# Layer of graph attention, linear attention and eight experts: expert results scattered with accumulation onto the residual in memory, and small stages reordered

### What does this kernel compute?

```python
# x (6250, 256) f32; D = 256, 8 experts, hidden 1024, top 2
xn = _layernorm(x)
x = x + gnn(xn, ...) + mix(xn, ...)          # graph attention and linear attention
# mix ends in: out = rmsnorm(out @ w_out + b_out, g_out); return out + xn
u = _layernorm(x)
logits = u @ Wr + br
top_p, top_idx = top_k(softmax(logits), 2)
weights = top_p / top_p.sum(-1)
n = _layernorm(u)                             # then gain and bias of each expert
h = gelu((n * ln_g[e] + ln_b[e]) @ W1[e] + b1[e])
y = h @ W2[e] + b2[e]
out = x + sum over the two chosen experts of weights * y
```

### Which lines change?

- Every row scattered to in_slots carries two more numbers, the token's number plus one and its weight (row of 258 instead of 256 floats). The dispatch uses four buffers, and ScalarE makes the second copy of each row.
- X is stored to a scratch tensor, sums, during the routing. In the expert loop VectorE takes the tags out of the loaded group, multiplies the group's result by the weights (two operations on 128x256), and GpSimd issues two indirect scatters of 128 rows each that add to the rows of sums. Empty slots are sent to spare rows. The adds of one group are waited for before the next are issued.
- The combine stage is replaced by two copies from sums to the output, on two queues.
- The bias of the mixing's output is folded into its weights (the scaled queries of each head sum to one times a factor), and the router's bias is added when its product is copied out; both had been products with a row of ones.
- In the mixing loop the transpose and the copy of the next tile's queries are issued ahead of this tile's product and its copies.
- The two series of 49 bn_stats are no longer waited for one by one.

```diff
@@ -555,7 +555,7 @@
...
-                (bout[0:1, :], v["mix_bout"].rearrange("(a c) -> a c", a=1)),
+                (bout, v["mix_bout"].rearrange("(a c) -> a c", a=1).to_broadcast([P, D])),
@@ -619,12 +619,16 @@
...
+            def keep_q(t, u):
+                act.wait_ge(S["q_t"], t + 1)
+                if not isinstance(t, int) or t > 1:
+                    act.wait_ge(S["mixed"], t - 1)
+                act.activation(qt[:, u, :], ps_t[u][:, 0, :], ACT.Copy).then_inc(S["q_t_kept"], 1)
+
             def mix_tile(i, u):
                 t = i * 2 + u
-                act.wait_ge(S["q_t"], t + 1)
-                if not isinstance(i, int) or i > 0:
-                    act.wait_ge(S["mixed"], t - 1)
-                act.activation(qt[:, u, :], ps_t[u][:, 0, :], ACT.Copy).then_inc(S["q_t_kept"], 1)
+                if not isinstance(t, int) or t + 1 < NT:
+                    keep_q(t + 1, 1 - u)
                 act.wait_ge(S["mixed"], t + 1)
...
+            keep_q(0, 0)
@@ -645,11 +650,10 @@
...
-            with dve.Fori(0, NT) as t:
-                c.turn(t, 1)
-                c.link(dve.bn_stats(stats[:, bass.ds(t, 1), :].rearrange("p a c -> p (a c)"), X[:, bass.ds(t, 1), :].rearrange("p a c -> p (a c)")))
-            c.done(NT)
             c.straight()
+            for t in range(NT):
+                last = c.tick(dve.bn_stats(stats[:, t, :], X[:, t, :]))
+            c.need(last)
@@ -762,7 +766,7 @@
...
-            c.publish(dve.tensor_copy(wc, ps_m[:, 0:D]), S["wc_kept"], 1)
+            c.publish(dve.scalar_tensor_tensor(wc, bout, 1.0 / MH, ps_m[:, 0:D], ALU.mult, ALU.add), S["wc_kept"], 1)
@@ -853,21 +857,26 @@
...
+            def turn_q(t, u):
+                if not isinstance(t, int) or t > 1:
+                    pe.wait_ge(S["q_t_kept"], t - 1)
+                pe.wait_ge(S["q_scaled"], t + 1)
+                pe.transpose(ps_t[u][:, 0, :], qs[:, u, :], ident[:]).then_inc(S["q_t"], 1)
+
             def mix_tile(i, u):
                 t = i * 2 + u
+                if not isinstance(t, int) or t + 1 < NT:
+                    turn_q(t + 1, 1 - u)
                 if not isinstance(i, int) or i > 0:
-                    pe.wait_ge(S["q_t_kept"], t - 1)
                     pe.wait_ge(S["mix_kept"], t - 1)
-                pe.wait_ge(S["q_scaled"], t + 1)
-                pe.transpose(ps_t[u][:, 0, :], qs[:, u, :], ident[:]).then_inc(S["q_t"], 1)
                 pe.wait_ge(S["q_t_kept"], t + 1)
-                pe.matmul(ps_g[u][:, 0:D], qt[:, u, :], wc, start=True, stop=False)
-                pe.matmul(ps_g[u][:, 0:D], ones[0:1, :], bout[0:1, :], start=False, stop=True).then_inc(S["mixed"], 1)
+                pe.matmul(ps_g[u][:, 0:D], qt[:, u, :], wc, start=True, stop=True).then_inc(S["mixed"], 1)
 
...
+            turn_q(0, 0)
@@ -1254,8 +1263,9 @@
...
-    in_slots = nc.dram_tensor("in_slots", [EG * SG, D], FP32).ap()
-    out_slots = nc.dram_tensor("out_slots", [EG * SG, D], FP32).ap()
+    W = D + 2
+    in_slots = nc.dram_tensor("in_slots", [EG * SG, W], FP32).ap()
+    sums = nc.dram_tensor("sums", [NT * P + SG, D], FP32).ap()
@@ -1301,7 +1313,7 @@
...
-                sp.dma_start(br_sb[:], br.rearrange("(a e) -> a e", a=1)).then_inc(ld, 16)
+                sp.dma_start(br_sb[:], br.rearrange("(a e) -> a e", a=1).to_broadcast([P, NE])).then_inc(ld, 16)
@@ -1315,7 +1327,10 @@
...
-                sp.wait_ge(S["slots_cleared"], n)
+                sp.dma_start(sums[NT * P:NT * P + SG, :].rearrange("(p t) c -> p t c", p=P), zero[:, 0:ST, 0:D]).then_inc(S["slots_cleared"], 16)
+                for t0 in range(0, NT, 7):
+                    sp.dma_start(sums[t0 * P:(t0 + 7) * P, :].rearrange("(t p) c -> p t c", p=P), X[:, t0:t0 + 7, :]).then_inc(S["slots_cleared"], 16)
+                sp.wait_ge(S["slots_cleared"], n + 16 * (1 + NT // 7))
...
+                pool.iota(tokens[:], pattern=[[P, NT]], base=1, channel_multiplier=1, allow_small_or_imprecise_dtypes=True)
+                pool.iota(nobody[:], pattern=[[P, ST]], base=NT * P + 1, channel_multiplier=1, allow_small_or_imprecise_dtypes=True)
@@ -1365,18 +1382,19 @@
...
-                with dve.Fori(0, NT) as t:
-                    c.turn(t, 1)
-                    c.link(dve.bn_stats(stats[:, bass.ds(t, 1), :].rearrange("p a c -> p (a c)"), X[:, bass.ds(t, 1), :].rearrange("p a c -> p (a c)")))
-                c.done(NT)
                 c.straight()
+                for t in range(NT):
+                    last = c.tick(dve.bn_stats(stats[:, t, :], X[:, t, :]))
+                c.need(last)
...
+                dve.wait_ge(S["f_loaded"], 96)
+
                 def keep_logits(t, u):
                     dve.wait_ge(S["logits_done"], t + 1)
-                    dve.tensor_scalar(prob[:, bass.ds(t, 1), :].rearrange("p a c -> p (a c)"), ps_l[u][:, 0:NE], 1.0, None, ALU.mult).then_inc(S["logits_kept"], 1)
+                    dve.tensor_tensor(prob[:, bass.ds(t, 1), :].rearrange("p a c -> p (a c)"), ps_l[u][:, 0:NE], br_sb[:], ALU.add).then_inc(S["logits_kept"], 1)
@@ -1478,8 +1496,8 @@
...
                     for k in range(KC):
-                        pe.matmul(ps_l[u][:, 0:NE], ut[:, u, k, :], wr_sb[:, k, :], start=(k == 0), stop=False)
-                    pe.matmul(ps_l[u][:, 0:NE], ones[0:1, :], br_sb[:], start=False, stop=True).then_inc(S["logits_done"], 1)
+                        ins = pe.matmul(ps_l[u][:, 0:NE], ut[:, u, k, :], wr_sb[:, k, :], start=(k == 0), stop=(k == KC - 1))
+                    ins.then_inc(S["logits_done"], 1)
@@ -1494,49 +1512,61 @@
...
+            DB = 4
+            u_tile = sb(s2, "d_u", [P, DB, D])
+            v_tile = sb(s2, "d_v", [P, DB, 2, W])
+            slot_tile = sb(s2, "d_slot", [P, DB, 2], I32)
...
-                    t = i * 2 + u
+                    t = i * DB + u
                     tt = bass.ds(t, 1)
-                    if not isinstance(i, int) or i > 0:
-                        dve.wait_ge(S["d_ready"], t - 1)
                     dve.tensor_scalar(u_tile[:, u, :], X[:, tt, :].rearrange("p a c -> p (a c)"), mean1[:, tt], rstd1[:, tt],
                                       ALU.subtract, ALU.mult).then_inc(S["d_normed"], 1)
                     if not isinstance(i, int) or i > 0:
                         dve.wait_ge(S[f"dispatched{u}"], i * 32)
                     dve.tensor_scalar(slot_tile[:, u, :], slot_of[:, tt, :].rearrange("p a c -> p (a c)"), 1.0, None, ALU.mult)
                     dve.wait_ge(S["d_normed"], t + 1)
-                    dve.tensor_scalar(v_tile[:, u, :], u_tile[:, u, :], mean2[:, tt], rstd2[:, tt], ALU.subtract, ALU.mult).then_inc(S["d_ready"], 1)
...
+                    dve.tensor_scalar(v_tile[:, u, 0, 0:D], u_tile[:, u, :], mean2[:, tt], rstd2[:, tt], ALU.subtract, ALU.mult).then_inc(S["d_ready"], 1)
+                    dve.tensor_scalar(v_tile[:, u, :, D:D + 1].rearrange("p n a -> p (n a)"), tokens[:, tt].broadcast_to([P, 2]), 1.0, None, ALU.mult)
+                    dve.tensor_scalar(v_tile[:, u, :, D + 1:W].rearrange("p n a -> p (n a)"), weight[:, tt, :].rearrange("p a c -> p (a c)"), 1.0, None, ALU.mult).then_inc(S["d_tagged"], 1)
...
+            @block.scalar
+            def _(act):
+                def tile(i, u):
+                    act.wait_ge(S["d_ready"], i * DB + u + 1)
+                    act.activation(v_tile[:, u, 1, 0:D], v_tile[:, u, 0, 0:D], ACT.Copy).then_inc(S["d_doubled"], 1)
...
             @block.gpsimd
             def _(pool):
                 def tile(i, u):
-                    pool.wait_ge(S["d_ready"], i * 2 + u + 1)
+                    pool.wait_ge(S["d_tagged"], i * DB + u + 1)
                     pool.sem_inc(waits_passed, 1)
                     for n in range(2):
-                        pool.indirect_dma_start(in_slots, bass.IndirectOffsetOnAxis(slot_tile[:, u, n:n + 1], 0), v_tile[:, u, :],
+                        if n:
+                            pool.wait_ge(S["d_doubled"], i * DB + u + 1)
+                            pool.sem_inc(waits_passed, 1)
+                        pool.indirect_dma_start(in_slots, bass.IndirectOffsetOnAxis(slot_tile[:, u, n:n + 1], 0), v_tile[:, u, n, :],
                                                 None).then_inc(S[f"dispatched{u}"], 16)
@@ -1557,9 +1587,12 @@
...
-            slot_in = carve([2, ST, D], "u j c", u=2, j=ST)
+            slot_in = carve([2, ST, W], "u j c", u=2, j=ST)
             slot_out = carve([2, ST, D], "u j c", u=2, j=ST)
 
+            token_i = sb(s2, "token_i", [P, 2, ST], I32)
+            nobody_f = sb(s2, "nobody_f", [P, ST])
+            slot_weight = sb(s2, "slot_weight", [P, 2, ST])
@@ -1602,6 +1634,7 @@
...
                     wait(sp, "x_turned", g - 1)
+                    wait(sp, "tags_kept", g - 1)
@@ -1622,11 +1655,14 @@
                 def put_out(i, u):
                     g = i * 2 + u
                     wait(pool, "out_kept", g + 1)
```

(131 more changed lines are left out.)

### What does the profiler show before the change?

One profiled execution on the slowest core, in us unless ns is written; L12 is line 12 of the kernel. 1 busy time (PEld: TensorE's weight loads), 2 busy tenths in 40 slices (PEclk: granted clock), 3 DMA queues, 4 the chain that ended last, 5 costly groups with the idle time before them and its releaser, 6 DMA issues. The chain is left out here.

```text
span 4766.8 us, 70409 instructions
## 1 busy us (share of the span) xinstructions
PE 2630.3 (55%) x15239; PEld 2054.5 (43%) x15239; DVE 3132.1 (66%) x7822; ACT 1928.3 (40%) x5940; POOL 2014.3 (42%) x2078
## 2 busy tenths in 40 slices
PE   0011067571466666666666666666652409999970
PEld 0011034330344444444444444444442409999970
DVE  7988777404566666666666666666656538888863
ACT  3000022220355555555555555555540107777750
POOL 0000000000677777777777777777740250000017
PEclk9965588555688877887778887778875559999995
DMA  2000000000445444445444444445473036666644
GB/s 68 0 0 0 10 25 28 2 0 0 148 132 132 130 130 132 133 132 132 128 133 133 133 132 130 130 132 132 133 79 133 30 114 206 211 214 220 210 148 149
DMA packets 249706, 520.33 MB, mean 109 GB/s; under 512 B 57729, under 2 KB 149302, under 8 KB 248000
## 3 DMA queue, kind: packets, MB, share of 16 engines
q0 software_dynamic: 100672, 281.18, 23.0%
q1 hardware_dynamic: 140254, 230.98, 14.7%
q10 hardware_dynamic: 8738, 7.71, 0.5%
HBM read 458.94 MB, written 59.85 MB: 109 GB/s over the span
## 5 line engine op out<-in xcount | busy, mean ns | idle before, releaser
L1041 POOL DMA_INDIRECT rows<-table,indices x1808 | 1764.0, 976 | 576.4 <-issue 543.7
L1242 PE MATMUL ps_sum<-rows,keys 128*128 128x265 f32 x3616 | 1098.2, 455 | 252.8 <-ACT rows L1069 248.3
L1242 PEld LDWEIGHTS ps_sum<-rows,keys 128*128 128x128 f32 x3616 | 772.4, 225 | 489.3 <-ACT rows L1069 216.2
L1069 ACT ACTIVATE rows<-rows 128x64 f32<-128x64 f32 x3616 | 908.2, 338 | 0.0
L909 POOL MEMSET acc<- 128x12740 f32 x1 | 10.7, 10714 | 1174.7 <-POOLq L477 1174.7
L1104 DVE TENSOR_TENSOR_SCAN ps_hr<-lane_breaks,ps_hr 16x512 f32<-16x512 f32 x113 | 137.5, 1217 | 492.8 <-PE ps_hr L1218 492.8
L1163 DVE SCALAR_TENSOR_TENSOR acc<-acc,scale,part 128x65 f32 x1808 | 398.4, 282 | 66.4 <-DVE part L1156 17.8
L1230 PE MATMUL ps_turned<-identb,in_row_t 128*128 128x128 bf16 x1808 | 225.5, 264 | 300.1 <-DVE rows L1127 219.2
L1065 ACT ACTIVATE keys<-ps_turned 128x512 f32<-128x512 bf16 x452 | 265.2, 587 | 240.9 <-PE ps_turned L1230 240.9
L1759 PE MATMUL ps_y<-w_parts,hid 128*128 128x256 f32 x2688 | 349.9, 287 | 2.9 <-DVE hid L1720 0.5
L1156 DVE TENSOR_TENSOR part<-ps_sum,scale 128x260 f32<-128x260 f32 x452 | 193.7, 429 | 226.5 <-issue 225.2
(11 more groups left out here) (330 smaller groups left out, 4160.8 us busy)
## 6 DMA issues: line engine op xcount, KB each, us to landing
acc<-in_L_ffn_W_dram SPq DMA_DIRECT2D x112, 1024.0 KB, 5.9
ranks<-ranks_kept SPq DMA_DIRECT2D x113, 512.0 KB
rows<-table,indices POOLq DMA_INDIRECT x1808
in_slots<-zero SPq DMA_DIRECT2D x8, 1792.0 KB, 19.1
acc<-in_slots SPq DMA_DIRECT2D x56, 256.0 KB, 4.8
out_slots<-acc POOLq DMA_DIRECT2D x56, 256.0 KB, 6.9
table<-acc ACTq DMA_DIRECT2D x49, 130.0 KB, 1.9
X<-in_x_dram SPq DMA_DIRECT2D x6, 1024.0 KB
```

The lines of the kernel that those rows point to most:

```text
L1041: pool.indirect_dma_start(rows[:, u, t, 0:TW], None, table, bass.IndirectOffsetOnAxis(indices[:, u, t:t + 1], 0)).then_inc(S[f"gathered{u} ...
L1069: act.activation(heads[:, t, h, 0:HD], heads[:, t, h, 0:HD], ACT.Copy, scale=heads[:, t, h, HD:HP]).then_inc(S["last_messages_made"], 1)
L1242: ins = pe.matmul(ps_sum[:, g, 0:TW + HEADS + 1], in_row[:, g * GT + k, :], rows[:, u, g * GT + k, 0:TW + HEADS + 1], start=(k == 0), stop ...
```

### How fast was the old version?

| | before |
|---|---|
| time, median of 2 | 4772.93 us |
| the profiled execution's own time / its span | 4768.52 us / 4766.8 us |
| busy PE / DVE / ACT / POOL | 55% / 66% / 40% / 42% |
| attention mixing loop, 49 tiles | about 920 to 1095 us, granted clock 0.50 |
| routing, tile by tile | about 3662 to 3752 us, granted clock 0.50 |
| filling in_slots with zeros (14 MB) | over by 3660 us |
| dispatch | about 3777 to 3908 us |
| expert loop, 56 groups, granted clock 1.00 | about 3928 to 4623 us; PE busy 99% |
| combine | about 4634 to 4767 us |
| weight load in the loop, 1024 KB, from issue to landing | 5.9 us |
| store of a group to out_slots, 256 KB, from issue to landing | 6.9 us |
| indirect scatter in the dispatch, 128 rows, from issue to landing | 2.4 us |

### What happened to the run time?

New time over old: 0.9469, so faster.

The changed kernel takes 4519.47 us (median of 2 runs, 4519.01 to 4519.92) against 4772.93 us: ratio 0.9469, 95% interval 0.9428 to 0.951, 253 us faster. The forecast was 4590 us, 4520 to 4670. The stages of the two profiled executions, in us, by the starts of their instructions; each bn_stats row runs to the start of the stage that uses its result (the 49 instructions alone take 46.1 us before and 16.1 us after in the first series, 44.3 and 16.1 us in the second). "All else" is what the other rows leave of the span.

The account below looks back on a forecast made before the run. Stages between barriers each have their own limit, so savings reach the end: 4773 - 80 (mixing) - 48 (bn_stats) - 22 (router) - 88 (combine) + 5 (dispatch) + 50 (expert loop, last scatters) = 4590 us, range 4520 to 4670.

Parts of the forecast that it names:

- the mixing loop: Mixing loop, 49 tiles: next transpose issued ahead and bias product gone leave TensorE's 1.7 us a tile, minus 80 us.
- the expert loop: Expert loop: VectorE's new work delays the second product, each of 56 turns grows about 0.8 us, plus 45 us.
- the end of the program: Combine stage, 133 us paced by GpSimd's gathers, becomes copies of 6.4 MB taking 45 us: minus 88 us.
- Two stages that the forecast left at nothing: Attention and the loop adding the mixing's result: no term in the prediction, forecast change 0.
- The strongest other side, slow accumulating scatters: Expert loop: a group's two scatters need 16 us, not fitting a 12.3 us turn; plus 200 us, total 4750 to 4790.
- The two series of bn_stats: Both bn_stats series lose their waits on themselves, 25.2 and 23.3 us: minus 48 us.
- The router's tiles: Router's tiles, about 1.8 us each with TensorE busy throughout: without the bias product, minus 22 us.
- The dispatch: Dispatch: longer rows and the second wait cost plus 5 us; storing X hides behind the routing.

### Why the time fell by more than was forecast

The change took 253 us away (4772.93 to 4519.47 us), where 183 us had been forecast with a lowest time of 4520 us. The direction was right, but the time lies just outside the range. Three terms came out better than forecast: the mixing loop by 43 us, the expert loop by 37 us, the end of the program by 24 us. Two stages that the forecast left at nothing grew by 47 us together. That the time lies so close to the range is luck, for without these 47 us it would be about 4472 us (an estimate).

- **The mixing loop, the step that failed.** The forecast said that the next tile's transpose and copy, issued ahead, break a chain between TensorE and ScalarE, and that TensorE's own work would then remain at 1.7 us a tile, minus 80 us. The chain did break, but 1.7 us is TensorE's work at the clock that the loop had before. The loop fell from 178.1 to 55.2 us, minus 122.9 us, 1.1 us a tile: the granted clock went from 0.50 to 1.00 (1.2 to 2.4 GHz), and ScalarE, busy 30.94 of 35 us, now sets the pace. The 43 us beyond the forecast's 80 are what the higher clock gave, by an estimate that takes the forecast's own sum for the lower clock; no run has both halves of the edit at 0.50. This loop is the larger of the two main causes of the whole result. The clock needed both halves of the edit. With the new order alone the loop took 121.3 us, TensorE busy all the time and the clock at 0.50; with the bias folded alone 121.8 us, TensorE busy 59%, the clock at 0.50. With the new order and the bias product made of 128 rows instead of one it took 66.4 us at 1.00. So once the chain was broken, the product with a row of ones, which looks like a price of one instruction, held the clock down for all others in this loop. The Trainium skill (TensorE: Matmul & The Clock Gate, What's actually happening) says that the gate sets the clock by how busy TensorE has been. By that rule alone the loop with TensorE busy all the time should have had the full clock; it had 0.50, so here the measurement decides, and which rows a product uses counts as well.
- **The end of the program.** The combine stage of 98 gathers, paced by GpSimd, became two copies in memory: minus 107 us from the last result to the end, where 83 were forecast. This is the second main cause. The copies move 6.4 MB in 22.2 us, not 45; the forecast took the pace of a single weight load and added for a bad spread over DMA engines, and the trace shows the 16 engines with a busy share of 0.90 and 0.95. With the accumulating scatters, the wider rows and the two copies put in and the rest of the change left out, the kernel took 4667.45 us, minus 101 us.
- **The expert loop.** The forecast let each turn grow by 0.8 us because VectorE's new work would delay TensorE's second product, plus 45 us. Its own figures, 1.5 us of new work against 0.8 us of slack, give 0.7 us, so 39 us. The turn grew by 0.14 us, plus 8 us in all. The two multiplications take 0.62 us together, not 0.82, and all the new work 1.17 us, not 1.5; by the same reckoning that alone would leave about 20 us (an estimate). The rest is that TensorE had waited for later operands of VectorE within the product (48 products in 6.30 us before, 6.01 after), so that a later start cost little. Reading slack at the first operand alone overstated the loss.
- **The strongest other side, slow accumulating scatters, did not come.** If the two scatters of a group needed 16 us, the loop was to grow by 200 us; it grew by 8. A scatter with accumulation takes 1.6 us of GpSimd against 0.98 us for a plain one of as many rows, and lands 6.8 us after its issue in the median, two in a turn of 12.4 us. What GpSimd waits for in the loop is VectorE's result (524.9 us of its 551.6 us of idle time).
- **The two series of bn_stats.** Forecast minus 48 us, measured minus 58.7 us in their own place. But straight code of 49 instructions ahead of loops was not free, and the forecast had nothing for it: attention, whose source is the same, grew from 2315.3 to 2352.5 us, and the loop that adds the mixing's result from 1.59 to 1.79 us a turn, some 47 us in all. With both series back as waiting loops attention took 2319.0 us and the kernel only 14.4 us more than the changed one; with the first series alone back, 2315.9 us and 4501.29 us, 18 us less than the changed kernel. So the first series, straight, gained 30 us and lost 47. Instruction loads within attention were 184 packets in the changed kernel and 9 in each of the others. The Trainium skill (Runtime: NRT & Kernel Launch, Instruction fetch mechanics) says that a taken branch out of the window of two pages held has to load its target first; the counts of 184 and 9 fit that. By which way GpSimd's gathers get longer (996 against 976 ns on average) no run shows: of the 99 gathers over 1.2 us in the changed kernel, 61 have no such load beginning within them or in the microsecond before. The adding loop lost its 0.2 us a turn without more loads: outside attention there are 21 in the changed kernel and 20 in the one before. That the straight first series causes both is shown; by which way it does is open.
- **The router's tiles and the dispatch.** The router's bias product gone brought 14.6 us where 22 were forecast: TensorE had been busy throughout, and with less work it came to wait for VectorE, 9.5 us for the next tile's input. The clock stayed at 0.50 there. The dispatch, forecast 5 us slower, was 3 us faster.

### What carries over to other kernels?

Where a chain of waits is broken, price TensorE's remaining work at both clock levels, and ask which engine sets the pace next. Give a bias product of one row a suspicious look: fold it, add it elsewhere, or use all rows. After unrolling a short loop, compare the turns of the loops behind it and the packets of the instruction queue; here 59 us gained gave 47 us back, and unrolling only the series behind the long loop kept its 28 us and made nothing else longer. Slack is read from every operand of the waiting stage, not from its first.

### What did the runs show of the hardware that was not expected?

- A loop with TensorE busy 100% stayed at a granted clock of 0.50 while every second product used one row; with 128 rows in its place it ran at 1.00 (121.3 and 66.4 us).
- Two copies from memory to memory of 3125 rows each, 3.2 MB, land in 19.7 and 21.7 us side by side.
- An accumulating scatter of 128 rows of 1 KB costs GpSimd 1602 ns, a plain one 976 ns. The accumulating one lands 6.8 us after its issue in the median.
- 49 straight instructions of VectorE added 175 instruction packets and 37 us to a later loop of 113 turns that GpSimd paces (184 packets and 2352.5 us with them, 9 and 2315.9 us with the waiting loop in their place).
